# A graph-attention layer and a graph convolution on one core: h and W1 products spread over the steps, s2 broadcast through HBM, exponential in place, row operations moved from GpSimd to VectorE

**Profiler page.** How to read it: one execution, slowest core, us unless ns; L and a number is a source line. 1 busy time by engine, 2 the same in 40 slices (tenths; PEclk the granted TensorE clock), 3 DMA queues, 4 the chain that set the end, 5 groups by cost and what they waited for, 6 DMA issues and landing times. The chain is left out here.

```text
span 545.4 us, 10466 instructions
## 1 busy us (share of the span) xinstructions
PE 486.6 (89%) x3416; PEld 444.2 (81%) x3416; DVE 467.0 (86%) x1138; ACT 415.1 (76%) x771; POOL 444.2 (81%) x752
## 2 busy tenths in 40 slices
PE   3387698999999999999999999999999999889974
PEld 3276686898998899898989899889989899779954
DVE  4989987989889988989899988989898988998725
ACT  2548667788787978788887888787987878897642
POOL 0158999798899979997999889997989889978863
PEclk9758999999999999999999999999999999999988
DMA  6931220111013101310014100310103001200102
GB/s 226 385 123 65 78 78 19 61 40 39 22 40 118 38 20 40 128 46 23 20 39 137 30 31 22 135 40 20 41 36 121 1 20 40 98 2 19 40 22 77
DMA packets 16904, 35.18 MB, mean 64 GB/s; under 512 B 2000, under 2 KB 2128, under 8 KB 16848
## 3 DMA queue, kind: packets, MB, share of 16 engines
q1 hardware_dynamic: 16848, 34.48, 18.4%
HBM read 26.08 MB, written 8.39 MB: 63 GB/s over the span
## 5 line engine op out<-in xcount | busy, mean ns | idle before, releaser
L732 PE MATMUL bank_att<-h_hi,pt_hi 128*128 128x256 f32 x512 | 148.9, 291 | 9.8 <-DVE pt_lo L674 9.8
L732 PE MATMUL bank_att<-h_lo,pt_hi 128*128 128x256 f32 x512 | 145.5, 284 | 0.0
L732 PE MATMUL bank_att<-h_hi,pt_lo 128*128 128x256 f32 x512 | 145.4, 284 | 0.0
L732 PEld LDWEIGHTS bank_att<-h_hi,pt_hi 128*128 128x128 f32 x512 | 98.0, 191 | 20.4 <-issue 15.7
L732 PEld LDWEIGHTS bank_att<-h_lo,pt_hi 128*128 128x128 f32 x512 | 98.1, 192 | 0.1
L732 PEld LDWEIGHTS bank_att<-h_hi,pt_lo 128*128 128x128 f32 x512 | 98.0, 191 | 0.0
L760 PE MATMUL bank_acc<-adjT_hi,x1s_hi 128*128 128x512 f32 x256 | 78.8, 423 | 9.7 <-DVE gt_lo L558 6.0
L591 DVE SCALAR_TENSOR_TENSOR score<-score 128x1024 f32<-128x1024 f32 x64 | 85.5, 1336 | 1.8 <-ACT score L499 1.3
L674 DVE TENSOR_TENSOR pt_lo<-bank_pt,pt_hi 128x512 fp32r<-128x512 f32 x128 | 82.0, 680 | 1.3 <-ACT pt_hi L484 0.6
L847 PE MATMUL bank_pt<-ident,prob 128*128 128x128 f32 x512 | 68.6, 278 | 14.8 <-DVE prob L582 10.5
L474 ACT ACTIVATE elu<-bank_att,per_row 128x256 f32<-128x256 f32 x64 | 30.4, 475 | 67.0 <-PE bank_att L732 57.3
(11 more groups left out here) (118 smaller groups left out, 1186.3 us busy)
## 6 DMA issues: line engine op xcount, KB each, us to landing
xT_sb<-xT_d SPq DMA_DIRECT2D x32, 256.0 KB, 2.7
x<-x_d SPq DMA_DIRECT2D x32, 256.0 KB, 3.6
out_d<-x SPq DMA_DIRECT2D x32, 256.0 KB, 2.0
adj_sb<-adj_d SPq DMA_DIRECT2D x8, 512.0 KB, 8.0
x<-adjT_d SPq DMA_DIRECT2D x8, 512.0 KB, 3.6
s2b<-W_d SPq DMA_DIRECT2D x1, 256.0 KB, 2.9
s2b<-a_d SPq DMA_DIRECT2D x1, 256.0 KB, 5.0
score<-W_d SPq DMA_DIRECT2D x1, 256.0 KB, 6.1
```

What stands on the lines that cost most here:

```text
L732: mm = pe.matmul(bank, lhs[l](p), rhs[r](p), start=first and j == 0, stop=last and j == len(passes) - 1, skip_group_check=skip)
```

**Timings so far.**

| | before |
|---|---|
| time, median of 3 runs | 548.06 us (546.52 to 549.6) |
| profiled execution's own time / span | 547.5 us / 545.4 us |
| busy share of the span: PE, DVE, ACT, POOL | 89%, 86%, 76%, 81% |
| granted TensorE clock, mean over the span | 0.968 |

**Task.**

```python
h = x @ W                                   # W 256 x 256
s1, s2 = h @ a1, h @ a2
e = leaky_relu(s1[:, :, None] + s2[:, None, :], 0.2) * adj
att = softmax(e, axis=2)
x = layernorm(x + elu(att @ h + beta * h))
d = where(deg > 0, rsqrt(deg), 0)           # deg = adj.sum(1)
norm_adj = adj * d[:, None] * d[None, :]
x = layernorm(x + norm_adj @ (x @ W1) + bias)
```

**Modification.**

- The two h tiles of a step are put in two places: one after each half of the attention product (the second one in `bank_mix` in place of `bank_pt[0]`). The W1 product is done in steps 4 to 7, one tile after each attention half. So each step has two such fillers.
- s2 of batches 1 to 7 is stored to HBM and read back as a broadcast; the transposes remain for batch 0 alone.
- ScalarE's exponential writes over the scores, and `prob` is gone; scores of tile n+3 are written once the transposes of tile n+1 are done.
- VectorE takes over the negated row maximum and both additions of epsilon; the mean's negated product becomes one GpSimd instruction in place of two. VectorE no longer makes the first low part of x; `xs_hi` and `xs_lo` get two buffers.
- On VectorE the row statistics of a tile move from the end of its step to the start of the next one, and the output pairs move one step later (steps 5, 6, 7 and the next 0).

```diff
+    s2_rows_d = nc.dram_tensor("s2_rows_d", (2, T, P), F32).ap()
...
+        def makes_h(b, t):
+            return batch_live(b + 1) and b >= 0 and t < 4
+        def out_pair(b, t):
+            if b == B and t >= 4:
+                return b - 1, t - 4
+            if b < B and t >= 5 and batch_live(b - 1):
+                return b - 1, t - 5
+            if t == 0 and batch_live(b - 2):
+                return b - 2, PAIRS - 1
+            return None
...
+            def broadcast_s2(b):
+                sp.wait_ge(s_ready, (b + 1) * T)
+                sp.dma_start(s2_rows_d[b % 2].rearrange("m p -> p m"), s12[:, b % 2, :, 1],
+                             allow_slow_non_contiguous=True).then_inc(s2_stored, 16)
+                sp.wait_ge(s2_stored, b * 16)
+                sp.wait_ge(z_ready, b * T)
+                sp.dma_start(s2b[:, :], s2_rows_d[b % 2:b % 2 + 1].rearrange("o m p -> o (m p)").to_broadcast([P, N])
+                             ).then_inc(s2b_in, 16)
...
 (GpSimd, in a step)
-                    pool.tensor_tensor(var_eps[:, one], mv[:, k, 1:2], eps[:, 0:1], ALU.add).then_inc(ve_done, 1)
...
-                    pool.tensor_tensor(mean_rstd[:, one], mv[:, k, 0:1], rstd[:, one],
-                                       ALU.mult).then_inc(mean_rstd_done, 1)
-                    pool.wait_ge(mean_rstd_done, n)
-                    pool.tensor_tensor(shift[:, one], mean_rstd[:, one], neg_one[:, 0:1],
-                                       ALU.mult).then_inc(shift_done, 1)
...
+                    pool.tensor_scalar(shift[:, one], mv[:, k, 0:1], rstd[:, one], -1.0, ALU.mult,
+                                       ALU.mult).then_inc(shift_done, 1)
...
-                if live(b, t, 2):
-                    k = (t + 2) % SR
-                    pool.wait_ge(max_done, n + 3)
-                    pool.tensor_tensor(neg_max[:, k:k + 1], row_max[:, k:k + 1], neg_one[:, 0:1],
-                                       ALU.mult).then_inc(negmax_done, 1)
...
 (ScalarE)
+            def make_z(m):
...
+                        act.wait_ge(s2b_in, m // T * 16)
...
+                wait(act, pt_done, 2 * m - 2)
...
+            def exp_of(m):
+                k, z = m % SR, score[:, m % ZR, :]
+                act.wait_ge(negmax_done, m + 1)
+                nc.scalar.activation(z, z, ACT.Exp, bias=neg_max[:, k:k + 1],
+                                     accum_out=row_sum[:, k:k + 1]).then_inc(exp_done, 1)
...
 (VectorE, the new order of a step)
+                out = out_pair(b, t)
+                if out:
+                    c, q = out
+                    residual(c, q)
...
+                if live(b, t, -1):
+                    k = (n - 1) % SR
+                    dve.wait_ge(r_done, n)
+                    dve.bn_stats(stats[:, k, :], x1[:, slot(u, t, -1), :]).then_inc(stats_done, 1)
                 if live(b, t, 2):
-                    leaky_of(b, t)
+                    leaky_of(n + 2)
...
+                    dve.bn_aggr(mv[:, k, :], stats[:, k, :]).then_inc(mv_done, 1)
+                if out:
+                    dve.wait_ge(omv_done, 2 * p + 2)
+                    dve.tensor_scalar(o_var_eps[:, two], o_mv[:, :, 1], EPS, None, ALU.add).then_inc(ove_done, 1)
...
+                    dve.tensor_scalar(var_eps[:, k:k + 1], mv[:, k, 1:2], EPS, None, ALU.add).then_inc(ve_done, 1)
                 if live(b, t, 1):
+                    scale_prob(n + 1)
+                if batch_live(b - 1) and t in (2, 3):
+                    rest_of_gt(b - 1, t - 2)
+                if makes_h(b, t):
+                    rest_of_h(b + 1, 1 - u, 2 * t, bank_pt[1])
...
+                    mask_and_max(n + 2)
+                if live(b, t):
+                    elu_of(n)
+                if live(b, t, 1):
+                    negate_inv(n + 1)
+                if live(b, t, 2):
+                    negate_max(n + 2)
+                if live(b, t, 1):
+                    rest_of_pt(n, 0)
+                if live(b, t, 1):
+                    rest_of_pt(n, 1)
+                if makes_h(b, t):
+                    rest_of_h(b + 1, 1 - u, 2 * t + 1, bank_mix)
...
 (TensorE)
+            def filler(b, u, t, j):
+                if makes_h(b, t) and j == 1:
+                    pe.wait_ge(x_split, b * PAIRS + PAIRS + t + 1)
+                    if t == 0:
+                        wait(pe, r2_done, b * T - T)
+                    else:
+                        pe.wait_ge(h_split, b * T + T + 2 * t - 0)
+                    make_h(2 * t + 1, [xs_hi[:, t % 2, :, :], xs_lo[:, t % 2, :, :]], bank_mix)
+                elif makes_h(b, t):
+                    pe.wait_ge(x_split, b * PAIRS + PAIRS + t + 1)
+                    pe.wait_ge(pt_split, (b * T + t) * 2 + 2)
+                    make_h(2 * t + 0, [xs_hi[:, t % 2, :, :], xs_lo[:, t % 2, :, :]], bank_pt[1])
+                elif batch_live(b - 1) and 4 <= t and b < B:
+                    q = t - 4
+                    if j == 0:
+                        if q % 2 == 0:
+                            pe.wait_ge(gt_split, b * 4 - 2 + q)
+                        if q == 0 and batch_live(b + 1):
+                            pe.wait_ge(h_split, b * T + T + 8)
+                        else:
+                            wait(pe, r2_done, b * T - T + 2 * q)
+                    times_w1(q, j, bank_mix)
...
                 if live(b, t):
...
-                    attend(u, 0)
+                    attend(n, u, 0).then_inc(att_half_done, 1)
+                filler(b, u, t, 0)
...
-                if batch_live(b + 1) and t == 5:
-                    pe.wait_ge(s2b_ready, b * 2 + 3)
-                    s2_rows(b + 1, 1 - u, 1)
+                    attend(n, u, 1).then_inc(att_done, 1)
+                filler(b, u, t, 1)
                 if live(b, t, 1):
...
+                    transpose_prob(b, t)
```

More of the change, by code:

```diff
@@ L107, in build @@
         o_var_eps, o_rstd, o_mean_rstd, o_shift = rings(sb("o_per_row", [P, 4, 4]))
-        stats = sb("stats", [P, SR, 6])
-        mv = sb("mv", [P, SR, 2])
+        moments = sb("moments", [P, 8 * SR + 16])
+        stats, mv, o_stats, o_mv = (moments[:, i:i + r * w].rearrange("p (r w) -> p r w", r=r) for i, r, w in (
+            (0, SR, 6), (6 * SR, SR, 2), (8 * SR, 2, 6), (8 * SR + 12, 2, 2)))
         x1 = sb("x1", [P, XS, D])
@@ L223, in load_xT @@
                 m = b * PAIRS + q
-                if isinstance(b, int) and b == 0:
+                if b == 0:
                     wait(sp, x_split, m - 1)
@@ new lines, in store_out, with reload_x @@
+            def store_out(c, q):
+                s = slot(c % 2, 2 * q)
+                sp.wait_ge(result_ready, c * PAIRS + q + 3)
+                if last_pair(c, q):
+                    sp.wait_ge(last_result_ready, 1)
+                sp.dma_start(out[c * PAIRS + q], x1[:, s:s + 2, :]).then_inc(out_done[s // 2], 16)
+            def reload_x(b, q):
+                if 2 <= b < B:
+                    sp.wait_ge(out_done[slot(b % 2, 2 * q) // 2], b // 2 * 16)
+                    load_x(b, b % 2, q)
@@ new lines, in round_ @@
+            def round_(b):
+                if batch_live(b + 1):
+                    load_xT(b + 1, 2)
+                reload_x(b, 3)
+                if batch_live(b + 1):
+                    load_xT(b + 1, 3)
+                for q in range(2):
+                    if batch_live(b + 2):
+                        load_xT(b + 2, q)
+                if batch_live(b + 1):
+                    broadcast_s2(b + 1)
+                store_out(b - 1, 0)
+                store_out(b - 1, 1)
+                reload_x(b + 1, 0)
+                store_out(b - 1, 2)
+                reload_x(b + 1, 1)
+                reload_x(b + 1, 2)
+                store_out(b - 1, 3)
@@ L324, in step @@
                     wait(pool, x1s_used, n - 3)
-                    if isinstance(b, int) and n in (2, 6):
+                    if n in (2, 6):
                         pool.wait_ge(dis_ready, n // 4 + 1)
@@ L378, in step @@
                     s = slot(u, t, -2)
-                    if isinstance(b, int) and n == 2:
+                    if n == 2:
                         pool.wait_ge(bias_in, 16)
@@ L407, in round_h, with normalize_out @@
                 nc.scalar.activation(h_hi[:, par, m, :], bank[:, 0:D], ACT.Copy).then_inc(h_rounded, 1)
[L409 to L412, removed]
+            def normalize_out(c, q):
+                act.wait_ge(oshift_done, c * PAIRS + q + 1)
+                for i in range(1 if last_pair(c, q) else 2):
+                    s = slot(c % 2, 2 * q + i)
                     last = nc.scalar.activation(x1[:, s, :], x1[:, s, :], ACT.Identity,
@@ L427, in round_gt, with copy_s2 @@
                     nc.scalar.activation(gt_hi[:, i, c, :], bank_acc[2 * i + c][:, :], ACT.Copy).then_inc(gt_rounded, 1)
[L429 to L432, removed]
+            def copy_s2(i):
+                act.wait_ge(s2row_done, i + 1)
```

(179 more changed lines are left out.)

236 lines of the change are left out of this document (56 added, 180 removed).

**Predicted.** TensorE's own work was taken as the floor: 56.2 us a batch plus 1.8 us of waits, 58.0 us, 1.9 us less over seven to eight batches, 14 to 15 us, with head and tail unchanged: 533 us, range 521 to 546.

**Outcome.** The edit saved 1.6% of the run time.

| | before | after |
|---|---|---|
| time, median | 547.77 us (546.52 to 549.6, 4 runs) | 539.04 us (537.82 to 539.52, 4 runs) |
| ratio after / before | | 0.984, 95% interval 0.981 to 0.986 |
| span of the profiled execution | 545.4 us | 537.7 us |

The change makes the kernel faster by 1.6%, 8.7 us, clear of the noise though less than 2%; 15 us had been forecast. Four views show where the time went. First the windows view of the changed kernel, the row that answers to the earlier trace rows, then the stretch 75 to 105 us in both kernels, that of before first (columns: window, length, busy us and instructions of PE, PEld (TensorE's weight loads), DVE, ACT, POOL, then granted TensorE clock, DMA share, GB/s).

What follows compares the result with a forecast made beforehand.

Steps and rivals of the forecast that it cites:

- The floor and the steady batch: Steady batches: TensorE's own work, 8 x 7.02 = 56.2 us, plus 1.8 us of waits, gives 58.0 us against 59.9.
- one saving for every batch: Whole kernel: 1.9 us less a batch, over seven to eight batches 14 to 15 us.
- head and tail: Start and end of the kernel: taken as unchanged by the change.
- The way to the other side: Every batch: VectorE's extra operations and order, or a late s2 trip, stall 2.5 us more; about 552 us, slower 0.14.
- What the s2 transposes cost: TensorE's step with the s2 transposes: 8.20 us against 7.02 us, so 1.2 us a batch goes.
- GpSimd's shorter step: GpSimd, after small operations move to VectorE: its shorter step removes nothing further.
- That VectorE would be level with TensorE: VectorE, with about 20 more small operations a batch: from 53.4 to some 56 us, level with TensorE.
- The even spread: TensorE's steps: every step gets two fillers at 7.02 us, 56.2 us a batch if nothing waits.
- VectorE's wait before the row statistics: VectorE loses its wait for GpSimd's residual, 13.7 us in about four batches, 3.4 us each.

**Why the prediction was right in direction and too large in size.**

**The main cause.** The kernel became faster by 8.7 us (7.7 us between the two profiled executions) because batches 1 to 7 took 15.1 us less: 13.1 us in batches 1 to 6 and 2.1 us in batch 7. In batches 1 to 6 TensorE stood idle for 6.2 us in place of 11.8 us, and the 48 transposes of s2, which had kept it busy for 7.5 us, were gone. The kernel became faster by no more than that because batch 0 grew by 7.4 us (69.83 to 77.23 us), where the s2 trip (store and broadcast through HBM) and ScalarE's check of adjT's low part, which the change had moved behind the `elu` pieces, came late. Putting the first s2 store ahead of the last adjT load took 4.0 us off batch 0, and the kernel took 535.44 us. Putting the check back behind the exponential as well took off 3.9 us more, to 69.32 us; the whole kernel gained nothing further (536.06 us), as in that execution ScalarE waited 4.6 us more for the later broadcasts.

**The floor and the steady batch: right.** The forecast took TensorE's work without waits as the floor, 8 x 7.02 = 56.2 us a batch, and guessed 1.8 us of remaining waits, 58.0 us. Batches 1 to 5 took 58.2 us in the mean (60.4 before; the forecast had 59.9). The two terms of the saving hold as well, as far as busy time tells: the transposes of s2 had kept TensorE busy for 1.25 us a batch (forecast 1.2), and its idle time fell by 0.9 us a batch (forecast 0.7, a guess).

**The step that failed: one saving for every batch.** The forecast multiplied the steady saving of 1.9 us by "seven to eight batches", put the first batch at no cost of its own, and took head and tail as unchanged. Head and tail did change by only -1.4 and +1.4 us, but batch 0 is no steady batch: it also loads, splits and checks adjT. There SyncE's one queue kept the s2 store of batch 1 behind an adjT load that waited for ScalarE, from 69.80 to 80.29 us; the store took 10.32 us and the broadcast 5.08 us, and ScalarE waited 6.20 us. The Trainium skill's page "DMA: Bandwidth & Descriptors", section "Rules for kernel authors", says that a strided last dimension lowers to one descriptor per element. The trace agrees: seven trips with a store of 1024 values each raised the packets under 512 B from 2000 to 9392, by 1056 for each trip.

The clock added to it. As the scores came late, TensorE stood still for 3.9 us before 98.92 us, and its granted clock was 0.51 from 98 to 105 us, the lower of its two levels (1.2 GHz; the upper is 2.4), where it was 1.00 before the change. Eight transposes took 1.97 us at 98.92 us, in that stretch, and 0.87 us at 108.72 us, after it. With the store put first the clock stood at 1.00 from 92 to 105 us. An earlier low stretch, 0.50 from 84.5 to 91 us, followed another pause of 3.9 us, which is not the broadcast's; one like it (0.51 from 85 to 92 us) stays with the store put first.

**The way to the other side was half met.** The forecast's strongest doubt was a late s2 trip in every batch, 2.5 us each and 552 us. It was late by 6.2 us once, and by 1.3 us over all later batches.

**What the s2 transposes cost: right as work, too high as time.** The forecast read 1.2 us a batch from one long step. With the transposes put back into the two banks of the transposed probabilities, batches 1 to 6 grew by only 0.6 us each: TensorE's idle time in them fell from 6.2 to 4.5 us, so part of the transposes filled its waits. (These 3.4 us in six batches come from one execution each; two kernels with the same code in these batches differed by 4.6 us, on two chips.) The kernel took 537.51 us, not told apart from the change (intervals of the ratio 0.976 to 0.985 and 0.981 to 0.986). So the trip brought no time that can be measured in sum, as what it gained in these batches it lost in batch 0 (4.5 us). What the transposes cost in their old place, no run shows by itself.

**GpSimd's shorter step: wrong.** The forecast said that it removes nothing further. With the negated maximum and both additions of epsilon back on GpSimd, within the changed kernel, it took 559.91 us, and batches 1 to 6 grew by 17.5 us. Longer s2 stores on the chip of that run may be up to 3.7 us of this, by ScalarE's waits for the broadcasts. ScalarE's wait for GpSimd's `x1s_lo` rose from 11.4 to 25.9 us and VectorE's wait for GpSimd's residual from 4.4 to 13.7 us (235 to 470 us). The small operations stood ahead of the large ones whose results other engines wait for. That VectorE would be level with TensorE was close: in batches 1 to 6 VectorE's busy time rose from 54.0 to 55.0 us a batch (the forecast had 53.4 and 56), beside TensorE's 56.9 us.

**The even spread: only W1's place counts.** The forecast took the spread as a matter of equal work per step. With both h tiles of a step put together between the attention halves and both W1 tiles at the step's end, the kernel took 566.16 us. The steps with h took the same time as spread; those with W1 took 8.2 to 9.0 us in place of 7.0 to 7.8, as VectorE's residual, the first of its step, waited 23.3 us for the product (235 to 470 us).

**VectorE's wait before the row statistics: too large.** The forecast said that VectorE loses its wait for GpSimd's residual, 3.4 us a batch. A part of that wait stayed: 5.3 us in batches 1 to 6, 0.9 us each. With the statistics back at the end of the step it was 13.5 us, and these batches grew by 6.5 us, 1.1 us each, nearly all of it at the last step of a batch; the kernel took 543.59 us.

**What stays open.** Each part was undone by itself within the changed kernel. In batches 1 to 6 these undoings cost 23.5 us (spread), 17.5 us (row operations), 6.5 us (statistics) and 3.4 us (s2), 50.9 us together, four times the 13.1 us that all gained. So the cost of undoing a part is not what the part brought. Either the parts depend on one another (the output pairs moved to the start of VectorE's step, for one, could make W1's place matter more), or a part that was not undone costs time; no run tells which. How much each would bring alone in the kernel before wasn't tried. Nor was the exponential in place taken back alone.

**What to carry to other kernels.**

Multiply a steady saving only by the steady batches, and walk through the first one by itself: there a shared, ordered DMA queue can hold a new transfer behind loads that wait for other work. Before moving a broadcast from an engine to a trip through memory, put the trip's store and load times beside the window they must fit, and start the store as soon as its data is there. A busy engine off the critical path still matters through its order: small operations ahead of a large one delay whoever waits for the large one.

**What the runs showed of the hardware.**

- From the issue of a store of 1024 separate 4-byte values, 4 KB, to the issue of the broadcast that waited for it went 8.2 to 10.8 us on one chip (three kernels) and 9.3 to 12.0 us on another (two kernels), from batch 2 on. The broadcast of 512 KB took 3.3 to 6.0 us to land.
- GpSimd's operations on one column of 128 values took between 192 ns (the negated maximum) and 839 ns (the power) in the mean before the change; the power took 569 ns after it. The two-column power took 705 ns before, 795 ns after, and 1260 ns with the row operations back on GpSimd. VectorE's one-column operations took 131 to 152 ns. (The profile's spans on GpSimd are rough.)
